# Graph network block: other order and engines for centring, masks and late copies

### Which function is being tuned?

```python
def layernorm(x): m = mean(x); v = mean((x - m)**2); return (x - m) / sqrt(v + 1e-5)   # over the 256 features

h   = maximum(layernorm(x), 0)
mi  = h @ W[:, :256].T ;  mj = h @ W[:, 256:].T
deg = adj.sum(1)
x   = x + deg[:, None] * (mi + b) + adj @ mj                 # layer 1

h   = maximum(layernorm(x), 0)
hh  = h @ W1                                                 # 256 -> 128
e   = leaky_relu((hh @ a[0]) + (hh @ a[1]).T, 0.2) + -1e9 * (1 - adj)
out = softmax(e) @ hh
x   = x + concatenate([out, hh], -1)                         # layer 2
```

### Which lines change?

In layer 1 ScalarE takes the second relu ahead of the second weight rounding, and VectorE its rest ahead of the second weight's rest; TensorE takes the products of the first two tiles in another order, with two warming matmuls ahead of them in place of three. VectorE centres tiles 4 to 7, which GpSimd did. ScalarE's second column cast comes after the last copy. In the loop, GpSimd centres tiles 0 to 5 of layer 2, which VectorE did; VectorE makes masks 2 and 3, and GpSimd makes mask 4 after the loop. Behind the loop VectorE does the last copy of h2T and the last two of hh, ScalarE takes the first half of tile 2's leaky relu early, the exponent of tile 0 is one instruction, and TensorE has three more warming matmuls.

```diff
+EARLY_ROWS = 3
+DVE_COPIED = 2
 DIRECT = 2
 ROWS_IN = (6, 7, 0, 1, 2, 3, 4, 5)
 ACT_MASKS = {4: 0, 5: 1}
-LOOP_MASKS = {4: 2, 5: 3, 6: 4}
-LATE_MASKS = {2: 5, 3: 6, 4: 7}
+DVE_MASKS = {4: 2, 5: 3}
+LATE_MASKS = {1: 4, 2: 5, 3: 6, 4: 7}
 X_LOADS = [(0, 1), (2, 3), (4, 5, 6, 7)]
-POOL_CENTERS = (4, 5, 6, 7)
...
-            def center1(t):
-                pool.wait_ge(moments_ready[0], t + 1)
-                pool.sem_inc(pool_passed)
-                pool.tensor_scalar(xn[:, t, :], xs[:, t, :], moments[:, 0, t, 0:1], None,
-                                   ALU.subtract).then_inc(xn1_pool, 1)
-
             for n in range(PAIRS):
-                for t in POOL_CENTERS[2 * n - 4:2 * n - 2] if n >= 2 else ():
-                    center1(t)
                 norm1_scale(n)
...
             def add_hh(t):
 
-                pool.wait_ge(hh_ready, t + 1)
+                if t < DVE_FROM:
+                    pool.wait_ge(hh_ready, t + 1)
+                else:
+                    pool.wait_ge(hh_dve, t - DVE_FROM + 1)
                 pool.tensor_tensor(xs[:, t, H:D], xs[:, t, H:D], hh[:, t, 0:H], ALU.add).then_inc(res_ready, 1)
 
 
+            def center2(t):
+
+                pool.tensor_scalar(xn[:, t, :], xs[:, t, :], moments[:, 1, t, 0:1], 0.0, ALU.subtract,
+                                   ALU.max).then_inc(xn2_pool, 1)
+
             for t in range(T):
-                if t in LOOP_MASKS:
-                    if t < COUNTED_FROM:
-                        pool.wait_ge(x1_ready, t + 1)
-                    else:
-                        pool.wait_ge(xn_ready[1], t)
-                    pool.sem_inc(pool_passed)
-                    make_mask(LOOP_MASKS[t])
                 pool.wait_ge(moments_ready[1], t + 1)
                 pool.sem_inc(pool_passed)
+                if t < COUNTED_FROM:
+                    center2(t)
...
+            hi1(1)
             weight_round(1)
-            hi1(1)
             hi1(2)
             linear_copy(0)
             hi1(3)
             linear_copy(1)
             hi1(4)
             linear_copy(2)
-            linear_copy(3)
+            adj_columns(0)
             hi1(5)
-            adj_columns(0)
-            linear_copy(4)
+            for t in range(3, T):
+                linear_copy(t)
             adj_columns(1)
...
-            for t in range(5, T):
-                linear_copy(t)
...
-                act.wait_ge(n_spread, EARLY if cols.stop == N // 2 else T)
-                act.wait_ge(hh_ready, t + 1)
+                act.wait_ge(n_spread, EARLY if cols.stop < N else T)
+                if t < DVE_FROM:
+                    act.wait_ge(hh_ready, t + 1)
+                else:
+                    act.wait_ge(hh_dve, t - DVE_FROM + 1)
...
-            hh_copy(T - 2)
-            hi2(T - 1)
+            leaky(2, halves[0])
             leaky(0, halves[1])
             leaky(1, halves[1])
...
-                if t == 0:
-                    for h, cols in enumerate(halves):
-                        act.activation(scores[:, cols], scores[:, cols], ACT.Exp, bias=neg_max[:, 0:1], scale=-1.0,
-                                       accum_out=den_half[:, h:h + 1]).then_inc(p_ready, 1)
-                    return
...
-                if t == 0:
-                    hh_copy(T - 1)
                 if t < T - 2:
-                    leaky(t + 2)
+                    leaky(t + 2, slice(N // 2 if t + 2 < EARLY_ROWS else 0, N))
...
+            lo1(1)
             weight_rest(1)
-            lo1(1)
             dve.wait_ge(x_loaded[1], 16)
             stats1((2,))
             center1(2)
@@ -507,15 +498,18 @@
             lo1(2)
             dve.wait_ge(x_loaded[2], 16)
             stats1((4, 5))
+            center1(4)
+            center1(5)
+            lo1(3)
             mj_rest(0)
-            lo1(3)
             stats1((6, 7))
             mj_rest(1)
+            center1(6)
+            center1(7)
             lo1(4)
             mj_rest(2)
-            mj_rest(3)
             lo1(5)
-            for t in range(4, T):
+            for t in range(3, T):
...
+            def make_mask(t):
+
+                dve.wait_ge(adj_loaded[t], 16)
+                dve.tensor_scalar(mask[t], mask_raw[:, t, :], -NEG, NEG, ALU.mult, ALU.add).then_inc(mask_dve, 1)
+
             for t in range(COUNTED_FROM):
                 first_layer(t)
                 stats2(t)
                 if t + COUNTED >= COUNTED_FROM:
                     add_mi(t + COUNTED)
-                center2(t)
                 if t < K:
                     attention_sums(t)
+                if t in DVE_MASKS:
+                    make_mask(DVE_MASKS[t])
             for t in range(COUNTED_FROM, T):
                 add_neighbours(t)
                 stats2(t)
                 center2(t)
+                if t == T - 1:
+                    scale_n(t - 1)
                 dot_n(t)
-            for t in range(DIRECT_FROM, T):
-                scale_n(t)
+            scale_n(T - 1)
...
+            def hi2_last():
+
+                dve.wait_ge(t_done[1], T)
+                dve.tensor_copy(h2T[:, :, N - P:N], t_bank[(T - 1) % 2][:, 0:K * P]
+                                .rearrange("p (k c) -> p k c", k=K)).then_inc(h2_dve, 1)
+
+            def hh_copy(t):
+
+                dve.wait_ge(hh_done, t + 1)
+                dve.wait_ge(rstd_ready[1], t + 1)
+                dve.sem_inc(dve_passed)
+                dve.tensor_scalar(hh[:, t, :], hh_bank[t % 2][:, 0:HC], rstd[:, 1, t:t + 1], None,
+                                  ALU.mult).then_inc(hh_dve, 1)
+
             first_scores(0)
+            hi2_last()
             first_scores(1)
             scores(1)
+            for t in range(DVE_FROM, T):
+                hh_copy(t)
             copy_pT(0, slice(0, T // 2))
...
+            def first_linear():
+
+                for t in range(2):
                     pe.wait_ge(h_hi_ready, t + 1)
-                    if t >= LIN_BANKS:
-                        pe.wait_ge(lin_read, t - LIN_BANKS + 1)
-                for f in range(K):
-                    if tiles[0] == 0:
-                        pe.wait_ge(wl_hi_ready, f + 1)
-                    for t in tiles:
-                        nc.tensor.matmul(lin_bank[t % LIN_BANKS], hT_hi[:, f, P * t:P * t + P], wl_hi[:, f, :],
-                                         start=f == 0, stop=False)
-
-            def linear_rest(t):
-
-                rows = slice(P * t, P * t + P)
-                bank = lin_bank[t % LIN_BANKS]
-                for f in range(K):
                     if t == 0:
-                        pe.wait_ge(wl_lo_ready, f + 1)
-                    nc.tensor.matmul(bank, hT_hi[:, f, rows], wl_lo[:, f, :], start=False, stop=False)
-                pe.wait_ge(h_lo_ready, t + 1)
-                products(bank, [(hT_lo[:, f, rows], wl_hi[:, f, :]) for f in range(K)], first=False).then_inc(lin_done, 1)
+                        pe.wait_ge(wl_hi_ready, 1)
+                    linear_rounded(t, 0)
+                pe.wait_ge(wl_lo_ready, 1)
+                linear_weight_rest(0, 0)
+                linear_weight_rest(1, 0)
+                pe.wait_ge(wl_hi_ready, K)
+                linear_rounded(0, 1)
+                linear_rounded(1, 1)
+                pe.wait_ge(wl_lo_ready, K)
+                linear_weight_rest(0, 1)
+                linear_rows_rest(0)
+                transpose1(2)
+                linear_weight_rest(1, 1)
+                linear_rows_rest(1)
...
-                pe.wait_ge(xn_ready[1], t + 1)
+                if t < COUNTED_FROM:
+                    pe.wait_ge(xn2_pool, t + 1)
+                else:
+                    pe.wait_ge(xn_ready[1], t - COUNTED_FROM + 1)
...
-            keep_warm(single[0][:], 3)
-            linear((0, 1))
-            linear_rest(0)
-            transpose1(2)
-            linear_rest(1)
-            linear((2,))
+            keep_warm(single[0][:], 2)
+            first_linear()
+            linear(2)
...
             for t in range(DIRECT_FROM, T):
                 spread_n(t)
+            keep_warm(single[0][:], 3)
             attention_rows(T - 1)
...
             def transpose_p(t):
                 for half in range(2):
-                    if t == 0 or half == 0:
-                        pe.wait_ge(p_ready, half + 1 if t == 0 else t + 2)
+                    if half == 0:
+                        pe.wait_ge(p_ready, t + 1)
...
-                    pe.wait_ge(hh_ready, T)
+                    pe.wait_ge(hh_ready, DVE_FROM)
+                    pe.wait_ge(hh_dve, DVE_COPIED)
```

More of the change, by code:

```diff
@@ L48, in build @@
     DIRECT_FROM = T - DIRECT
+    DVE_FROM = T - DVE_COPIED
     EARLY = T // 2
@@ L98, in build @@
         den = sb("den", [P, T])
-        den_half = sb("den_half", [P, 2])
         rden = sb("rden", [P, T])
@@ L149, in build @@
         mask_pool = sem("mask_pool")
+        mask_dve = sem("mask_dve")
         deg_ready = sem("deg_ready")
@@ L153, in build @@
```

(89 more changed lines are left out.)

### What did one profiled run look like?

How to read it: one execution, slowest core, us unless ns; L and a number is a source line. 1 busy time by engine, 2 the same in 40 slices (tenths; PEclk the granted TensorE clock), 3 DMA queues, 4 the chain that set the end, 5 groups by cost and what they waited for, 6 DMA issues and landing times.

```text
span 72.8 us, 1414 instructions; the slowest of 8 cores (72.3 to 72.8 us)
## 1 busy us (share of the span) xinstructions
PE 66.2 (91%) x462; PEld 56.2 (77%) x462; DVE 51.1 (70%) x136; ACT 48.5 (67%) x89; POOL 29.9 (41%) x56
## 2 busy tenths in 40 slices
PE   3998799798999999999999999697999999999960
PEld 1334478475789999999999986266899999999950
DVE  1029898935325599999999686977889999994410
ACT  3404507475999942998994768799997998763000
POOL 1005205999998331544868630051450342240000
DMA  0599999999999999999400000000000120300331
GB/s 0 146 301 292 293 293 257 351 295 369 311 331 338 313 342 315 329 335 353 180 11 5 0 0 0 0 0 0 0 9 0 45 99 0 143 1 20 133 108 36
DMA packets 4183, 11.56 MB, mean 159 GB/s; under 512 B 464, under 2 KB 976, under 8 KB 4176
## 3 DMA queue, kind: packets, MB, share of 16 engines
q1 hardware_dynamic: 4032, 11.41, 48.2%
q10 hardware_dynamic: 144, 0.07, 0.4%
HBM read 10.42 MB, written 1.05 MB: 158 GB/s over the span
## 4 chain that ended last, share of the span: by engine, by line
PE 66%; ACT 10%; DMA 6%; DVE 5%; issue 5%; POOL 4%; DVEq 0%; POOLq 0%; ACTq 0%
PE single L830 17%; PE single L721 11%; PE single L722 10%; PE pair L655 10%; PE pair L650 6%; DMA xs<-in_front 6%; POOL xn L249 4%; ACT adj_t_raw L365 3%; ACT adj_t_raw L411 3%; DVE stats L436 2%; PE single L650 2%; PE single L700 2%; PE n_bc L751 2%; PE single L690 2%; PE pair L677 2%
## 5 line engine op out<-in xcount | busy, mean ns | idle before, releaser
L721 PE MATMUL single<-mj_hi,adjT 128*128 128x258 f32 (+1 forms) x64 | 16.2, 292 | 0.0
L830 PE MATMUL single<-hh,adj_t_raw 128*128 128x128 f32 x128 | 15.7, 276 | 0.1
L722 PE MATMUL single<-mj_lo,adjT 128*128 128x256 f32 x64 | 15.6, 281 | 0.0
L830 PEld LDWEIGHTS single<-hh,adj_t_raw 128*128 128x128 f32 x128 | 14.9, 192 | 0.3 <-DVE adj_t_raw L614 0.3
L721 PEld LDWEIGHTS single<-mj_hi,adjT 128*128 128x128 f32 x64 | 12.1, 189 | 0.2
L722 PEld LDWEIGHTS single<-mj_lo,adjT 128*128 128x128 f32 x64 | 12.1, 189 | 0.1
L365 ACT ACTIVATE adj_t_raw<-n_bc,hh 128x1024 f32<-128x1024 f32 (+1 forms) x10 | 9.2, 941 | 1.1 <-PE n_bc L751 1.1
L655 PE MATMUL pair<-ident,adj_t_raw 128*128 128x128 f32 x64 | 8.7, 276 | 1.3 <-ACT adj_t_raw L408 0.7
L265 POOL TENSOR_SCALAR mask_raw<-mask_raw 128x1024 f32<-128x1024 int32 x6 | 6.3, 1049 | 8.7 <-DVE neg_max L588 7.6
L228 POOL TENSOR_SCALAR rstd<-moments 128x1 f32<-128x1 f32 (+1 forms) x12 | 2.8, 234 | 16.7 <-DVE moments L440 16.3
L436 DVE BATCH_NORM_STATS2 stats<-xs 128x6 f32<-128x256 f32 x16 | 6.5, 422 | 4.2 <-DMA xs<-in_front 3.9
(11 more groups left out here) (76 smaller groups left out, 110.5 us busy)
## 6 DMA issues: line engine op xcount, KB each, us to landing
adj_t_raw<-in_adj_t SPq DMA_DIRECT2D x8, 512.0 KB, 13.3
mask_raw<-in_adj SPq DMA_DIRECT2D x8, 512.0 KB, 18.9
out<-xs SPq DMA_DIRECT2D x3, 256.0 KB, 2.3
xs<-in_front SPq DMA_DIRECT2D x2, 256.0 KB, 4.8
wl_raw<-in_front SPq DMA_DIRECT2D x2, 256.0 KB, 4.8
xs<-in_front SPq DMA_DIRECT2D x1, 512.0 KB, 6.7
small<-in_front SPq DMA_DIRECT2D x1, 384.0 KB, 7.5
out<-xs SPq DMA_DIRECT2D x1, 128.0 KB, 1.9
```

The source lines that it names most:

```text
L721: nc.tensor.matmul(bank[:, 0:width], w, mj_hi[:, j, 0:width], start=j == 0, stop=False)
L722: ins = nc.tensor.matmul(bank[:, 0:D], w, mj_lo[:, j, :], start=False, stop=j == T - 1)
L830: ins = nc.tensor.matmul(o_bank[t % O_BANKS][:, 0:H], pT[t % 2][:, j, :], hh[:, j, 0:H], start=j == 0, stop=j == T - 1)
```

### How long did it take before?

| | |
|---|---|
| time, median of 3 (lowest to highest) | 74.64 us (74.58 to 75.91) |
| the profiled execution: time / span | 74.72 us / 72.8 us |
| busy share of the span: PE, DVE, ACT, POOL | 91%, 70%, 67%, 41% |
| chain that ended last, by engine | PE 66%, ACT 10%, DMA 6%, DVE 5%, issue 5%, POOL 4% |
| granted clock of TensorE, all cores | 1.00 |

### What was expected?

The prediction took TensorE to set the end, so the change pays where TensorE's gapless stretches start earlier: 74.64 - 1.1 (layer 1) - 0.5 (softmax start) = 73.0 us, 8 times in 10 between 72.4 and 73.9.

### Faster or slower?

New time over old: 0.974, so faster.

| | before | after |
|---|---|---|
| time, median of all executions | 74.72 us | 72.80 us |
| ratio, 95% interval | | 0.974 (0.970 to 0.978) |
| span of the profiled execution | 72.8 us | 70.9 us |

The ratio is worth 1.9 us (1.7 to 2.2). One execution of four took 79.83 us, with a granted clock of 0.83 to 0.84 on the cores of one die; like the 75.91 us of the kernel before, it counts in the medians and not in the ratios.

A forecast was written before the change was run, and what follows sets the result against it.

The forecast's parts named there:

- 1.1 us from layer 1: Layer 1: VectorE centres two tiles in 0.60 us, GpSimd in 1.83; last transposes and the products behind them about 1.1 us earlier.
- nothing from the adjacency loop: Adjacency loop: GpSimd's longer centring fits its 2.6 us round; VectorE gives up six centrings, takes two masks; counted as zero.
- 0.5 us from the start of the softmax: Start of the softmax: ScalarE's shorter, reordered list brings the third exponent about 0.6 us earlier; 0.5 us reaches the matmuls.
- The limit that I named behind it: End of layer 1: VectorE's list of statistics, aggregates, centrings and rests, from 11.50 us, ends at 16.2 us.
- GpSimd's 1.05 us that I had as the bound: Loop: VectorE takes two masks, which took GpSimd 1.05 us each, and gives up six centrings of 0.35 us.
- the way to a slower kernel that I named: Loop: masks and GpSimd's slower work make VectorE over 1.5 us late at tiles 6 and 7; both gains lost, 75.2 us.
- The second exponent: Start of the softmax: a 0.35 us copy leaves ScalarE's list, half a 1.10 us leaky relu moves ahead; 0.9 us earlier.
- The third: Third exponent, start of the softmax: held by VectorE's scores of tile 2, whose list is no shorter; gains about 0.6 us.

### Why the prediction came out right, and where its terms were off

The forecast was 73.0 us, between 72.4 and 73.9; the kernel takes 72.80 us against 74.72, a ratio of 0.974 (0.970 to 0.978). The forecast was a sum of three terms: 1.1 us from layer 1, nothing from the adjacency loop, 0.5 us from the start of the softmax. The traces, as medians over the eight cores, have 1.61 us, a loss of 0.18 and 0.33. The main part was seen rightly; that the total came so near is in part luck, since a gain that was sized too small and two terms that were put too high partly cancel.

**The main cause.** In the kernel before, GpSimd centred tiles 4 to 7 of layer 1 at 0.92 us a tile, and TensorE could transpose the last tile only when that was done, at 17.3 us on the slowest core. VectorE does it at 0.30 us a tile. With this one part of the change in the kernel before, it took 73.59 us against 74.88 of the kernel before beside it, a ratio of 0.982 (0.979 to 0.985): 1.4 of the 1.9 us. With the whole change except this part, it took 74.26 us, a ratio of 0.990: without this part the change is 1.2 us slower. The saving reaches the end because TensorE works through from there to the end of the adjacency loop: that loop took 19.1 us before and 19.3 after, and simply starts earlier.

**The size of that term: near for the centring, short for layer 1.** I forecast 1.1 us for layer 1. Centring alone moved the start of the loop by 1.13 us in the median core (21.93 to 20.80). But the whole change moved it by 1.61 us. The step that missed is the rest of the change in layer 1, the early order of relus and first products and the new lists of ScalarE and VectorE, which the sum counted as nothing. ScalarE had the second weight's rounding, and so the wait for that weight's transfer, ahead of the second relu; with centring alone TensorE waited up to 1.63 us for that relu. The order alone, with GpSimd's centring left, gave a ratio of 0.996 (0.994 to 0.998), 0.3 us. Centring, order and the new lists together gave 73.16 us, a ratio of 0.978 (0.972 to 0.984), and the loop started at 20.44 us, 0.36 us earlier than with centring alone. How much of this 0.36 us is the lists was not isolated.

**The limit that I named behind it was the wrong one, and its size was off too.** I had VectorE's list close the stage at 16.2 us: 11.5 us, where its statistics of tiles 4 and 5 start, and 4.7 us of work, each instruction with its whole duration. From those statistics to the end of tile 7's centring VectorE takes 4.0 us in the changed kernel and also with centring alone, because an instruction starts before the row of the one in front of it has ended: two statistics and their aggregates took 0.87 us to the next instruction, not the 1.04 us of their two rows. GpSimd had been through 5.77 us after the same start. So VectorE is through early enough: in the changed kernel at 14.93 us on the slowest core, and the transposes start at 15.17 us, when TensorE's own matmuls in front of them are done; with centring alone at 15.18 us in the median core, and the transposes at 15.77. That the 1.13 us of centring alone equals my 1.1 us is therefore luck: I took it from VectorE's list, and what set it is TensorE's own work. Once the centring is fast, TensorE's own work is the limit, and what counts is how early it can start. With centring alone that is set by its first products, which wait for the relu behind the second weight; in the changed kernel it is set, on the slowest core, by the third tile's transfer and centring, and on four of the eight cores TensorE works through from its first transposes.

**The loop: forecast at zero, a small loss measured.** The swap of centring and masks brings nothing, as forecast: with the loop as before in the changed kernel, it took 72.88 us, no different. VectorE takes 0.69 us for a mask, less than GpSimd's 1.05 us that I had as the bound, and waits 0.84 us for TensorE at the last tile; the way to a slower kernel that I named, VectorE late at the last tiles, did not come about. The loop itself is 0.18 us longer, with or without the swap. The chain of the changed kernel has these steps at the end of the loop's first round and the start of its second, with the rows of ScalarE's second column cast (the second tile of the adjacency, which the second round needs) and of TensorE's weight load for that round:

```profile
22.19 0.29 PE single L759
22.48 0.12 PE single L760
22.60 0.23 PE single L759
...
21.34 1.05 ACT L315 CAST adjT<-adj_t_raw 128x1024 fp32r<-128x1024 int32 x1
...
22.44 0.19 PEld L759 LDWEIGHTS single<-mj_hi,adjT 128*128 128x128 f32 x1
```

A matmul step of 0.12 us grows to 0.29 and 0.23 us there. The first of the two is no loss of the change, for the kernel before has it too (24.17 0.30 on its slowest core). The second is new, 0.11 us. The second cast ends at 22.39 us and the load starts at 22.44; the change had put that cast behind ScalarE's last copy, and in the kernel before it was done by 21.06 us, ahead of the loop. The step of 0.23 us is in the five kernels that have ScalarE's new list, whose loops take 19.24 to 19.27 us in the median core, and not in the three that have the old one, with 19.12 to 19.13 us. The cast was not moved by itself.

On three of the eight cores, the slowest among them, the loop takes 19.54 to 19.57 us. These are the three on which ScalarE waits over 0.7 us at about 29 us for the transfer of the rows that it counts neighbours in (1.05 us on the slowest), so that its copies, which TensorE needs, come later. On the other cores it waits 0.6 us at most at a time, and in the kernel before, which comes to this place later, on none. This is read from the rows and was not tried. The row of the slowest core:

```profile
29.28 1.06 ACT L375 ACTIVATE adj_t_raw<-mask_raw 128x1024 f32<-128x1024 int32 x1 [1.05 <-DMA mask_raw<-in_adj]
```

**The tail: right in its direction, forecast at 0.5 us, measured at 0.33.** The tail is what stands behind the loop. With its start as before in the changed kernel (all copies on ScalarE, the exponent of tile 0 in two halves, the leaky relu of tile 2 in one piece, no added warming) it took 73.47 us (ratio 0.978, 0.973 to 0.983), and from the end of the loop to the last result 29.31 us against 28.98. The times that follow count from VectorE's last addition of the loop on the slowest core. The second exponent was to come 0.9 us earlier and comes at 6.31 us instead of 7.27. The third was to gain 0.6 us; it came at 9.04 us, and at 9.39 before: 0.35 us. I had it held by VectorE's scores of tile 2, and it does wait 0.50 us for them, but they start at 7.79 us instead of 7.58. The step that I left out is the exponent of tile 0, now undivided: it starts at 4.59 us as before, but takes 1.15 us where the first half took 0.72, so the first transposes start at 5.89 us instead of 5.46, and VectorE's copies of the transposed tile, which stand ahead of the scores, at 6.58 instead of 6.15. The two copies of hh that VectorE took over, 0.61 us together, are not the reason: VectorE is through with them and then waits 0.36 us for these transposes.

TensorE's granted clock was 1.00 in both kernels (0.997 on one core of the changed one), the higher of its two levels, 2.4 GHz, so none of the difference is the clock's.

The Trainium skill, GPSIMD Engine Reference, section "Engine selection", gives VectorE for elementwise work on a tile, and has GpSimd at about line rate for one input. Here the same centring took 0.92 us on GpSimd and 0.30 on VectorE, a factor of three, and the measurement decides.

### What carries over to other kernels?

Follow the chain of waits through a stage and look for the slow engine that closes it: work there is worth moving even to a fuller engine, if that engine's list has it done before the consumer comes. Then ask what limits next, and look at the front of the stage, where an operation that waits for a transfer must not stand ahead of one whose data are there. Behind a stretch in which the bound engine never waits, a swap between other engines brings nothing, however much shorter it makes a list. A stage that starts earlier can also come to meet a transfer that does not. When you estimate a list, take the steps from one start to the next in the rows: their durations overlap, and here their sum was 4.7 us where the list took 4.0.

### What did the runs show of the hardware?

- The subtraction on a 128x256 tile took GpSimd 0.92 us; with a maximum as second operation it took 1.14 us at least. In the two rounds in which VectorE made a mask, it took 1.78 us on the slowest core (1.55 to 1.79 over all cores): 0.64 us more, about one mask of 0.69 us, while the mask kept its 0.69. In size this agrees with the Trainium skill, SBUF — State Buffer, section "Who interferes with whom": in VectorE's two-port modes one of the two engines holds the shared ports for a whole instruction and the other stands still. The section gives the ports to the one that issues first; here GpSimd's row starts first on every core (33.52 against 33.68 us on the slowest) and GpSimd is the one that grows, so these rows do not bear out the order; the start of a row on GpSimd is rough.
- The first transfers differ by over a microsecond between the cores of one execution: VectorE's first statistics, which wait for them, started between 3.65 and 5.08 us in the kernel before. A stage near the start is better judged by the median over the cores than by the slowest one.
